# Last third of a graph network layer: gated update, statistics, turn and routing in one stage; routed tiles gather and scatter their own rows

## The chip, the cores and the metric

One core of a Trainium2 chip runs the whole program in one launch. The metric is the device time of that launch in microseconds (us). Five engines matter here: PE (TensorE, matrix products and transposes; its weight loads are listed as PEld), DVE (VectorE), ACT (ScalarE), POOL (GpSimd, which also issues the indirect DMAs) and SP (SyncE, which issues the plain DMAs).

## The reference, cut to what matters

There are 6250 nodes with 256 channels, padded to 49 blocks of 128 nodes. The change touches the end of the third layer and the whole of the fourth:

```python
# third layer, end (spa: one number per node; gate: one row of 256 channels, one graph only)
spa = sigmoid(segment_sum(msg, dst) + gcn_b)
x = x + (xn * spa + xn + xn * gate)          # xn = layernorm(x)
# fourth layer
xf = layernorm(x)
H = gelu(xf @ W1 + b1)                        # 256 -> 1024
probs = softmax(H @ Wg + bg)                  # 1024 -> 8 experts
assign = argmax(probs)
out = x + sum over e of where(assign == e, probs[:, e] * (H @ Wd[e] + bd[e]), 0)
```

The logits need `H` of every node, so `H` is computed twice: once for the routing, in node order, and once for the routed tiles, in expert order.

## The kernel before

`build` strings stages together. A stage is an `nc.Block()` with one instruction stream for each engine, and it ends when all of them have ended, so that two stages never overlap. `st.hand_back()` is a barrier of all engines, a clearing of semaphores, and a second barrier. `NX = 49` is the number of blocks that hold nodes, `NB = 50` the padded number; a window (`WINDOW = 4`) is four blocks, 512 nodes. From the third layer's end on the stages are:

- `combine_and_gate` (line 2183) leaves `x`, its `mean` and `rstd`, the row `gate` (already 1 + gate) and `g`, and `scatter_to_columns` (line 2452) sums the neighbours' values with DVE and PE into `sums`.
- `gated_update` (line 2537): for each block DVE normalises a row block (line 2581), multiplies it by `factor`, which ACT makes from `gate` and `spatial` (lines 2563, 2569), and adds it to `x` (lines 2585, 2587).
- Two stages that load the first weight and its bias (`move`, line 2862; `load_columns`, line 2873).
- `layernorm_stats` (line 132): 50 `bn_stats` (line 147), seven small DVE operations, a square root on ACT, a reciprocal.
- `turn` (line 1443): DVE normalises a block (line 1464), PE transposes it (line 1477), ACT copies it to `xt` (line 1488), two blocks in flight.
- `route_one` (line 2590): for each of 12.5 windows 8 pieces of the hidden layer (`r_ph`, line 2643), Gelu on ACT (line 2677), the product with `Wg` two pieces later (`r_pl`, line 2637), and a small turn of the 8 lines of logits (line 2658). Meanwhile SP loads the eight `Wd` (8 MB).
- `slots` (line 1748): from the picks, the slot of each node in expert order and the expert of each of `T2 = 56` tiles.
- `scatter_rows` (line 1842): DVE normalises each block again (line 1865), POOL scatters it by an indirect DMA (line 1892) to `routed_rows` in DRAM, at the nodes' slots.
- `routed_tiles` (line 2716): 28 steps of two tiles. SP loads the rows (line 2747), PE transposes them in the middle of the step before (line 2777), DVE copies them (line 2831), PE makes the hidden layer (line 2796), ACT the Gelu (line 2820), PE the product with the expert's `Wd` (line 2786), DVE adds `bd` (line 2841), SP stores the result to `routed_y` (line 2754). The order is written by hand, two steps in a loop body.
- `gather_rows` (line 1908): for each block POOL gathers the finished rows (line 1938), DVE adds them, scaled by `share`, to `x` (line 1960). A last stage (`move`, line 2862) writes `x` to `out`.

`slot_tables` (line 1554) is used only by the second layer before the change. It inverts a slot list: for each block DVE makes two one-hot tables (lines 1613, 1615) and PE adds their product to a table (line 1598), from which come `node_at` (which node a slot holds) and `back_at` (where its row goes back; a slot without a node has an address past the end). The second layer's tiles (`mixture_tiles`, line 1978) already gather and scatter with these on POOL (lines 2016, 2022). `clears` (line 2918) zeroes `routed_rows` (7.3 MB) and `placed_values` in DRAM during the sort at the program's start.

Of the kernel before, what the change touches and what calls it, by code (L numbers as in the profile page):

```python
# [27 lines left out]
P = 128  # L28
# [540 lines left out]
def part_tables(nc, st, rows, start, row_no, ident, ones, before, iota_free, iota_part, row_edges, parts, cleared):  # L569
# [3 lines left out]
    with ExitStack() as ctx:  # L573
# [71 lines left out]
        with nc.Block() as block:  # L645
# [43 lines left out]
            def _(sp):  # L689
# [8 lines left out]
                sp.wait_ge(cleared, 32)  # L698
# [744 lines left out]
def turn(nc, st, name, x, affine, xt, ident, scale=None, shift=None):  # L1443


    with ExitStack() as ctx:
        rows = ctx.enter_context(nc.sbuf_tensor(f"{name}_rows", [P, 2, D], F32))
        pt = ctx.enter_context(nc.psum_tensor(f"{name}_pt", [P, 2, 512], F32))
        rows_step = st.sem(f"{name}_rows_step")
        pt_ready = st.sem(f"{name}_pt_ready")  # L1450
        out = st.sem(f"{name}_out")
        steps = len(affine)
        with nc.Block() as block:
            @block.vector
            def _(dve):
                with dve.Fori(0, NB // 2) as h:
                    b = h * 2
                    for k in range(2):
                        dve.wait_ge(pt_ready, b + 1)
                        of = x[:, bass.ds(b + k, 1), :].rearrange("p a d -> p (a d)")  # L1460
                        for n, (mean, rstd) in enumerate(affine):
                            if n:
                                dve.wait_ge(rows_step, (b + k) * steps + n)
                            nc.vector.tensor_scalar(rows[:, k, :], of, mean[:, bass.ds(b + k, 1)], rstd[:, bass.ds(b + k, 1)],
                                                    ALU.subtract, ALU.mult).then_inc(rows_step, 1)
                            of = rows[:, k, :]

            @block.tensor
            def _(pe):
                pe.sem_inc(pt_ready, 1)  # L1470
                with pe.Fori(0, NB // 2) as h:
                    b = h * 2
                    for k in range(2):
                        pe.wait_ge(out, b + 1)
                        pe.wait_ge(rows_step, (b + k + 1) * steps)
                        for c in range(DC):
                            last = nc.tensor.transpose(pt[:, k, c * P:(c + 1) * P], rows[:, k, c * P:(c + 1) * P], ident[:])
                        last.then_inc(pt_ready, 1)
# [1571 lines left out]
```

## Time and profile before

| | us |
|---|---|
| three runs: median (lowest to highest) | 6254.46 (6228.24 to 6257.0) |
| the profiled execution | 6225.37, its span 6223.6 |

| engine | busy us | share of the span |
|---|---|---|
| PE | 3815.5 | 61% |
| DVE | 3955.0 | 64% |
| ACT | 1989.0 | 32% |
| POOL | 2562.1 | 41% |

Such a page is read by stages and not by these shares: the stages run one after another, and each has an engine of its own that it waits for. The table that counts is therefore the view that gives each engine's busy time in chosen stretches, with the boundaries of the stages as cuts.

### The profile page before, as it was taken

Reading aid. Unit: us, or ns where it says so; the run is one execution under the profiler, and the core shown is the slowest. Engines: PE = TensorE matmul, PEld = TensorE weight load, DVE = VectorE, ACT = ScalarE, POOL = GpSimd, SP = SyncE. Lnnn points to the kernel's source line nnn. Section 1 sums busy time; section 2 is a strip of 40 time slices with the busy share of each in tenths; the row PEclk is TensorE's granted clock in tenths of the full one; section 3 lists DMA queues with packets and bytes.
Section 4 is the critical chain, followed back from the end, with each engine's and each line's share of the span. In section 5 each row is a group of like instructions: output and inputs, shape, how many; then the busy total and the mean of one; then the engine's idle time right before and its main releaser. Section 6 shows DMA issues by size and latency. Waiting matters only on the chain. (4 is left out here: it accounts for less than half of the span.)

```text
span 6223.6 us, 68477 instructions
## 1 busy us (share of the span) xinstructions
PE 3815.5 (61%) x15031; PEld 2642.9 (42%) x15033; DVE 3955.0 (64%) x5992; ACT 1989.0 (32%) x7595; POOL 2562.1 (41%) x2660
## 2 busy tenths in 40 slices
PE   5453292666666666666666415479975551994993
PEld 2232182444444444444444213245555551333883
DVE  7888795888888888888876533652227996002001
ACT  1111002555555555555544200313330002221331
POOL 0000387777777777777765530024433000003003
PEclk9776556888888888888876656689995775997996
DMA  4001215888888888888889731121113000101112
GB/s 147 36 31 58 76 36 177 242 241 241 241 241 241 241 241 242 241 240 241 241 212 179 173 97 70 48 100 55 54 54 92 0 0 7 61 0 59 34 34 93
DMA packets 365804, 795.96 MB, mean 128 GB/s; under 512 B 57679, under 2 KB 212580, under 8 KB 364966
## 3 DMA queue, kind: packets, MB, share of 16 engines
q0 software_dynamic: 183056, 588.92, 34.7%
q1 hardware_dynamic: 182686, 206.35, 9.7%
q8 instruction: 23, 0.38, 0.0%
q14 instruction: 39, 0.32, 0.0%
HBM read 641.30 MB, written 153.75 MB: 128 GB/s over the span
## 5 line engine op out<-in xcount | busy, mean ns | idle before, releaser
L1034 POOL DMA_INDIRECT at_kv<-kv_table,at_index x1920 | 1814.5, 945 | 667.2 <-issue 547.8
L1067 PE MATMUL at_sums<-at_weighted,ident 128*128 128x264 f32 x3840 | 1341.8, 509 | 873.4 <-DVE at_weighted L1175 873.0
L1067 PEld LDWEIGHTS at_sums<-at_weighted,ident 128*128 128x128 f32 x3840 | 898.2, 245 | 1288.6 <-DVE at_weighted L1175 1075.8
L1119 ACT ACTIVATE at_state<-at_state,at_fade 128x33 f32<-128x33 f32 x3840 | 870.6, 310 | 141.5 <-DVE at_state L1185 141.5
L1156 DVE TENSOR_TENSOR at_product<-at_kv,at_query 128x1024 f32<-128x1024 f32 x480 | 586.0, 1221 | 300.4 <-DMA at_kv<-kv_table,at_index 296.6
L1163 DVE TENSOR_REDUCE at_score<-at_product 128x32 f32<-128x1056 f32 x480 | 601.5, 1253 | 49.4
L1175 DVE TENSOR_TENSOR at_weighted<-at_kv,at_power 128x1056 f32<-128x1056 f32 x480 | 598.7, 1247 | 0.0
L1058 PE MATMUL at_query<-q_all,ident 128*128 x960 | 356.5, 460 | 88.1 <-PEq L887 76.8
L1110 ACT ACTIVATE at_power<-at_gap 128x32 f32<-128x32 f32 x480 | 96.5, 201 | 863.8 <-DVE at_gap L1169 863.8
L1785 POOL IOTA routed_slots_node<- 128x50 f32 x1 | 0.2, 174 | 798.1 <-ACTq L1782 798.1
L1058 PEld LDWEIGHTS at_query<-q_all,ident 128*128 128x128 f32 x960 | 236.5, 247 | 149.3 <-issue 89.0
L2486 PE MATMUL neighbours_table<-neighbours_heavy,neighbours_low 125*128 125x150 bf16 x1650 | 181.5, 299 | 140.1 <-DVE neighbours_heavy L2524 140.1
L2796 PE MATMUL rt_ph<-rt_xt,routed_w 128*128 128x256 f32 x896 | 229.9, 384 | 29.7 <-ACT rt_hidden L2820 28.7
L2127 PE MATMUL mx_ph<-mixture_w,mx_xt 128*128 x424 | 211.9, 622 | 53.8 <-ACT mx_xt L2045 53.8
L2486 PEld LDWEIGHTS neighbours_table<-neighbours_heavy,neighbours_low 125*128 125x128 bf16 x1650 | 176.0, 134 | 145.6 <-issue 145.6
L417 DVE TENSOR_TENSOR so_keys<-so_keys 128x1024 f32<-128x1024 f32 x171 | 209.5, 1225 | 25.1 <-ACT so_keys L486 19.7
L2022 POOL DMA_INDIRECT mixture_y<-mx_y,back_at x106 | 104.6, 987 | 282.7 <-DVE mx_y L2093 282.7
L2786 PE MATMUL rt_py<-routed_wd,rt_hidden 128*128 x896 | 220.8, 379 | 0.0
L523 POOL IOTA row_no<- 128x50 f32 x1 | 0.2, 189 | 523.2 <-ACTq L520 523.2
L2085 DVE TENSOR_TENSOR mx_raw<-mx_ph,mixture_b 128x512 f32<-128x512 f32 x106 | 73.3, 691 | 219.9 <-PE mx_ph L2127 219.9
L418 DVE TENSOR_TENSOR so_keys<-so_keys 128x1024 f32<-128x1024 f32 x171 | 208.3, 1218 | 0.0
L1185 DVE TENSOR_TENSOR at_state<-at_state,at_sums 128x264 f32<-128x264 f32 x480 | 202.6, 422 | 4.9 <-ACT at_state L1119 4.9
(534 smaller groups left out, 6299.2 us busy)
## 6 DMA issues: line engine op xcount, KB each, us to landing
part_states<-at_state SPq DMA_DIRECT2D x480, 136.0 KB, 3.5
at_kv<-kv_table,at_index POOLq DMA_INDIRECT x1920, 4.0
kv_table<-qkv_kv SPq DMA_DIRECT2D x50, 260.0 KB, 2.1
cg_rows<-mixture_y SPq DMA_DIRECT2D x12, 896.0 KB, 9.2
mixture_w<-in_L_ffn_W SPq DMA_DIRECT2D x16, 512.0 KB, 9.5
routed_wd<-in_L_ffn_Wd SPq DMA_DIRECT2D x8, 1024.0 KB, 12.0
routed_rows<-zero SPq DMA_DIRECT2D x1, 7296.0 KB, 26.9
rt_rows<-routed_rows SPq DMA_DIRECT2D x28, 256.0 KB, 2.7
```

Source lines behind the costliest of these rows:

```text
L417: nc.vector.tensor_tensor(to[:, :, 0, :], *pair, ALU.min).then_inc(exchanged, 1)
L1034: nc.gpsimd.indirect_dma_start(kv[:, u, j, :], None, kv_dram, bass.IndirectOffsetOnAxis(ap=index[:, u, j:j + 1], axis=0)).then_inc(gathere ...
L1058: nc.tensor.matmul(query[:, u % 2, 0:D], ident[:], q_all[:, bass.ds(block_no, 1), :].rearrange("p a d -> p (a d)"), start=True, stop=True) ...
L1067: last = nc.tensor.matmul(to, ident[:], weighted[:, u % RING, j, :], start=(j == 0), stop=(j == QUAD - 1))
L1119: last = nc.scalar.activation(state[:, u % SLOTS, at], state[:, (u - 1) % SLOTS, at], ACT.Copy, scale=fade[:, u % RING, h:h + 1])
L1156: nc.vector.tensor_tensor(product[:, :, :, 0:HD], kv[:, u % RING, :, 0:D].rearrange("p j (h d) -> p j h d", h=HEADS), query[:, v, 0:D].uns ...
L1163: nc.vector.tensor_reduce(score[:, v, 0:QUAD, :].rearrange("p j h -> p (j h)"), product[:].rearrange("p j h d -> p (j h) d"), AX.X, ALU.ad ...
L1175: nc.vector.tensor_tensor(weighted[:, u % RING, :, :].rearrange("p j (h d) -> p j h d", h=HEADS), kv[:, u % RING, :, KW:KVW].rearrange("p ...
L2127: last = nc.tensor.matmul(ph[:, k, :], xt[:, k, c * P:(c + 1) * P], w1_sb[:, bass.ds(e, 1), c, :].rearrange("p a h -> p (a h)"), start=(c ...
L2486: last = nc.tensor.matmul(table[:, 0:WIDE], low[:, u, t, :], heavy[:, u, t, :, :].rearrange("p v n -> p (v n)"), start=False, stop=False)
L2786: last = nc.tensor.matmul(py[:, u, k, 0:D], hidden[:, hc, k * P:(k + 1) * P], wd_sb[:, bass.ds(experts[k], 1), hc, :].rearrange("p a d -> ...
L2796: last = nc.tensor.matmul(ph[:, hc % PH, 0:2 * P], w1_sb[:, c, hc * P:(hc + 1) * P], xt[:, u, c, :], start=(c == 0), stop=(c == DC - 1))
```

## The change

- `gated_update`, the two loading stages, `layernorm_stats`, `turn` and `route_one` become one stage, `update_and_route`. The update takes two DVE operations a block, since `xn`, the normalised `x`, is now made beforehand by ACT, in `scatter_to_columns`. Statistics go by batches of blocks (0 to 4, 4 to 16, 16 to 49), with a square root for each on ACT. PE turns a window's blocks at the seventh hidden piece of the window before, ACT copies them. The loops are written out; 49 blocks are routed instead of 50. SP stores each block's normalised row and its updated `x` side by side to `routed_rows` (a row is now 512 wide, in node order), and issues the `Wd` loads after block 15.
- `slots` is followed by `slot_tables` in place of `scatter_rows`.
- `routed_tiles` moves its DMAs from SP to POOL. Each step has two gathers of rows (`node_at`), two gathers of one number a row (the share), and two scatters of finished rows to `out` (`back_at`, with a bound, so that slots without a node are dropped). The ring of rows is four deep. DVE adds `bd`, then multiplies by the share and adds the row of `x`.
- `gather_rows` and the last store are gone, as is the zeroing of `routed_rows`.
- One `hand_back` moves from behind the update to ahead of it.

```diff
-                sp.wait_ge(cleared, 32)
+                sp.wait_ge(cleared, 16)
...
 def scatter_to_columns(...):
+            @block.scalar
+            def _(act):
+                for b in range(NX):
+                    last = nc.scalar.activation(xn[:, b, :], x[:, b, :], ACT.Identity, bias=nshift[:, b:b + 1], scale=rstd[:, b:b + 1])
...
-def gated_update(...)
-def route_one(...)
+def update_and_route(...):
+    BATCHES = ((0, 4), (4, 16), (16, NX))
...
+                sp.dma_start(bias[:], gcn_b...).then_inc(loaded, 16)
+                sp.dma_start(b1_sb[:], b1...).then_inc(loaded, 16)
+                sp.dma_start(w1_sb[:], w1...).then_inc(loaded, 16)
+                sp.dma_start(wg_sb[:], wg...).then_inc(loaded, 16)
+                sp.dma_start(bg_sb[:], bg...).then_inc(loaded, 16)
+                for b in range(NX):
+                    sp.wait_ge(rows_ready, b + 1)
+                    sp.dma_start(rows_dram[b * P:(b + 1) * P, 0:D], rows[:, b, :]).then_inc(rows_left, 16)
+                    sp.dma_start(rows_dram[b * P:(b + 1) * P, D:2 * D], x[:, b, :]).then_inc(x_left, 16)
+                    if b == 15:
+                        for to, of in experts:
+                            sp.dma_start(to, of).then_inc(fetched, 16)
...
+                    pe.wait_ge(xt_ready, w + 1)
+                    for hc in range(HC):
+                        n = w * HC + hc
+                        if n >= 4:
+                            pe.wait_ge(h_ready, n - 3)
...
+                        if hc == LAG and w > 0:
+                            turn_lines(w - 1)
+                        if hc == TURN_AT and w + 1 < WINDOWS:
+                            turn_rows(w + 1)
...
+                        if hc == TURN_AT and w + 1 < WINDOWS:
+                            spread_x(w + 1)
+                        if (w, hc) == (0, 4):
+                            take_root(1)
+                        if (w, hc) == (2, 3):
+                            take_root(2)
...
+                act.wait_ge(loaded, 80)
+                act.wait_ge(pre_ready, 1)
+                nc.scalar.activation(spatial[:], pre[:], ACT.Sigmoid, bias=bias[:, 0:1]).then_inc(spatial_ready, 1)
+                take_root(0)
+                spread_x(0)
...
+                def update(b):
+                    if b >= 2:
+                        dve.wait_ge(step, 2 * b - 2)
+                    nc.vector.scalar_tensor_tensor(out=scaled[:, b % 2, :], in0=gate[:], scalar=spatial[:, b:b + 1], in1=xn[:, b, :],
+                                                   op0=ALU.add, op1=ALU.mult).then_inc(step, 1)
+                    dve.wait_ge(step, 2 * b + 1)
+                    nc.vector.tensor_tensor(x[:, b, :], x[:, b, :], scaled[:, b % 2, :], ALU.add).then_inc(step, 1)
+                    dve.wait_ge(step, 2 * b + 2)
+                    nc.vector.bn_stats(stats[:, b, :], x[:, b, :]).then_inc(measured, 1)
...
+                for n, (lo, hi) in enumerate(BATCHES):
+                    for b in range(done, hi):
+                        update(b)
+                    moments(n)
+                    done = min(hi + 2, NX)
+                    for b in range(hi, done):
+                        update(b)
+                    invert(n)
+                    for b in range(lo, hi):
+                        norm(b)
...
 def routed_tiles(...):
+    DEEP = 4
...
-            @block.sync
-            def _(sp):
-                def fetch(s, u):
-                    sp.dma_start(rows[:, u, :, :], tiles[:, bass.ds(s * 2, 2), :]).then_inc(came[u], 16)
...
+            @block.gpsimd
+            def _(pool):
...
+                def store(s):
+                    pool.wait_ge(y_ready, s * 2 + 6)
+                    for k in range(2):
+                        i = s * 2 + k
+                        nc.gpsimd.indirect_dma_start(
+                            out, bass.IndirectOffsetOnAxis(ap=back_at[:, i:i + 1], axis=0),
+                            y[:, s % 2, k, :], None, bounds_check=N - 1, oob_is_err=False).then_inc(y_left[s % 2], 16)
+                for s in range(DEEP):
+                    fetch(s)
+                pool.wait_ge(share_at_ready, 1)
+                pool.wait_ge(moved, 32)
+                for s in range(DEEP):
+                    fetch_factor(s)
+                for s in range(STEPS):
+                    store(s)
+                    if s + DEEP < STEPS:
+                        fetch(s + DEEP)
+                        fetch_factor(s + DEEP)
...
                     for k in range(2):
-                        nc.vector.tensor_tensor(y[:, u, k, :], py[:, u, k, 0:D], bd_sb[...], ALU.add).then_inc(y_ready, 1)
+                        nc.vector.tensor_tensor(plus[:, k, :], py[:, u % 2, k, 0:D], bd_sb[...], ALU.add).then_inc(plus_ready, 1)
+                    for k in range(2):
+                        dve.wait_ge(plus_ready, s * 2 + k + 1)
+                        nc.vector.scalar_tensor_tensor(out=y[:, u % 2, k, :], in0=plus[:, k, :], scalar=factor[:, u, k:k + 1],
+                                                       in1=rows[:, u, k, D:2 * D], op0=ALU.mult, op1=ALU.add).then_inc(y_ready, 1)
...
 def build(nc, a, out):
+        update_and_route(...)
+        slots(nc, st, "routed_slots", [pick], [slot], [spare], expert_of, ones, iota_part, before, T2)
+        slot_tables(nc, st, "routed_tables", [slot], T2, node_at, back_at, iota_free, stores, moved)
+        routed_tiles(...)
```

## Rows read from the trace of the kernel before

**Rows 1.** Busy time by stage: stretch, length, PE, PEld, DVE, ACT, POOL, granted clock, DMA.
```profile
5137.90:5291.40 153.50, 27.17 (x100) 17.87 (x100) 98.29 (x261) 43.15 (x103) 0.00 (x0) 0.51 0.03 8
5291.40:5575.50 284.10, 284.08 (x664) 89.04 (x664) 2.11 (x11) 74.68 (x108) 0.00 (x0) 0.99 0.10 33
5575.50:5589.00 13.50, 13.43 (x57) 7.40 (x56) 0.19 (x1) 4.46 (x9) 0.00 (x0) 1.00 0.00 1
...
5612.30:5690.10 77.80, 1.10 (x5) 0.74 (x5) 20.52 (x50) 0.00 (x0) 57.67 (x98) 0.50 0.25 89
5690.10:6127.50 437.40, 407.75 (x1900) 349.55 (x1900) 39.83 (x83) 138.90 (x252) 0.00 (x0) 1.00 0.10 32
6127.50:6223.60 96.10, 0.00 (x0) 0.00 (x0) 23.78 (x50) 0.00 (x0) 57.19 (x98) 0.51 0.44 136
```
**Rows 2.** Timeline of DVE (start, length, idle before): a stage's start with and without hand_back.
```profile
4814.73 0.12 DVE L2502 MEMSET neighbours_zero<- 128x75 uint32 x1 [1.87 <-PEq L97]
...
5137.93 0.21 DVE L2575 TENSOR_TENSOR gu_pre<-neighbour_sums,g 128x50 f32<-128x50 f32 x1 [0.62 <-PEq L2479]
```
**Rows 3.** Timeline of DVE in combine_and_gate: two blocks' starts, first and last small operation.
```profile
4747.62 0.99 DVE L2390 SCALAR_TENSOR_TENSOR x<-cg_rows,share,x 128x256 f32<-128x256 f32 x2
...
4748.98 0.99 DVE L2390 SCALAR_TENSOR_TENSOR x<-cg_rows,share,x 128x256 f32<-128x256 f32 x2
...
4751.84 0.17 DVE L2401 TENSOR_TENSOR mean<-stats 128x7 f32<-128x7 f32 x1
...
4753.07 0.17 DVE L2407 SCALAR_TENSOR_TENSOR rstd<-cg_spread,rstd 128x7 f32<-128x7 f32 x1
```
**Rows 4.** Timeline of ACT in the first window of route_one: the table load and a Gelu.
```profile
5295.31 1.28 ACT L2677 ACT_TABLE_LOAD   x1 [6.57 <-PE r_ph L2643]
...
5305.43 0.69 ACT L2677 ACTIVATE r_hidden<-r_ph,routed_b 128x512 f32<-128x512 f32 x1 [2.18 <-PE r_ph L2643]
```
**Rows 5.** Groups by line from 4300 us on: busy us, mean ns, idle before and its releaser.
```profile
L2061 ACT COPY mx_hidden_t<-mx_pt 128x512 f32<-128x512 f32 x72 | 40.8, 567 | 0.6 <-PE mx_pt L2137 0.6
...
L1477 PE MATMUL turn_third_pt<-ident,turn_third_rows 128*128 128x128 f32 x100 | 27.2, 427 | 124.2 <-DVE turn_third_rows L1464 124.2
...
L1464 DVE TENSOR_SCALAR turn_third_rows<-x,mean,rstd 128x256 f32 x50 | 18.4, 410 | 27.2 <-PE turn_third_pt L1477 26.4 <-PEq L1470 0.9
```
**Rows 6.** Instructions of one tile, second layer's slot_tables: ns min/median/max, first and last start.
```profile
L1613 DVE TENSOR_SCALAR mixture_tables_low_hot<-iota_free,mixture_tables_low,mixture_tables_value x98: 329/342/346, 4072.5 to 4115.4; 128x128 f32<-128x128 f32 x98
```
**Rows 7.** Timeline of all engines behind it: the second layer's tiles start.
```profile
4120.36 0.98 POOL L2016 DMA_INDIRECT mx_rows<-mixture_rows,node_at  x1 [49.24 <-SPq L2010]
4121.65 0.96 POOL L2016 DMA_INDIRECT mx_rows<-mixture_rows,node_at  x1 [0.30 <-issue]
...
4123.31 0.66 PE L2118 MATMUL mx_px<-ident,mx_rows 128*128 128x128 f32 x2 [6.90 <-DMA mx_rows<-mixture_rows,node_at]
```
**Rows 8.** Timeline of all engines in routed_tiles: first transposes, a later step's, the last addition.
```profile
5687.96 1.09 PE L2777 MATMUL rt_px<-ident,rt_rows 128*128 128x128 f32 x4 [86.29 <-DMA rt_rows<-routed_rows]
...
6072.78 0.60 PE L2777 MATMUL rt_px<-ident,rt_rows 128*128 128x128 f32 x4
...
6126.74 0.76 DVE L2841 TENSOR_TENSOR rt_y<-rt_py,routed_bd 128x256 f32<-128x256 f32 x2 [14.37 <-PE rt_py L2786]
```
**Rows 9.** DMA issues on the page: engine, count, median us from issue to landing.
```profile
at_kv<-kv_table,at_index POOLq DMA_INDIRECT x1920, 4.0
```
**Rows 10.** DMA issues from 4850 us on, in the same columns.
```profile
routed_w<-in_L_ffn_W SPq DMA_DIRECT2D x1, 1024.0 KB, 4.8
...
routed_rows<-routed_scatter_rows,routed_scatter_index POOLq DMA_INDIRECT x49, 2.4
routed_gather_rows<-routed_y,routed_gather_index POOLq DMA_INDIRECT x49, 2.8
```
**Rows 11.** DVE's waits from 50 to 250 us, where the zeroing lies: total us, times, longest.
```profile
DVE raw_src L404 <- DMA raw_dst<-in_dst: 14.1, 1, 14.1
DVE so_keys L428 <- PE so_turned L471: 4.2, 2, 2.1
```

More of the change, by code:

```diff
@@ L2559, in _, with take_root, spread_x @@
             @block.scalar
             def _(act):
-                act.wait_ge(loaded, 16)
+                def take_root(n):
+                    lo, hi = BATCHES[n]
+                    act.wait_ge(var_ready, n + 1)
+                    nc.scalar.activation(root[:, lo:hi], rstd[:, lo:hi], ACT.Sqrt).then_inc(rooted, 1)
+                def spread_x(w):
+                    wide = len(blocks_of(w)) * P
+                    act.wait_ge(turned, w + 1)
+                    if w >= 2:
+                        act.wait_ge(h_product, (w - 1) * HC)
+                    for c in range(DC):
+                        last = nc.scalar.copy(xt[:, w % 2, c, 0:wide], px[:, c, 0:wide])
+                    last.then_inc(xt_ready, 1)
@@ L2688, in _ @@
+                take_root(0)
+                spread_x(0)
+                for w in range(WINDOWS):
+                    window(w)
                 act.wait_ge(shift_ready, 1)
@@ L2840, in step @@
                     for k in range(2):
[L2841 removed]
+                        nc.vector.tensor_tensor(plus[:, k, :], py[:, u % 2, k, 0:D],
                                                 bd_sb[:, bass.ds(experts[k], 1), :].rearrange("p a d -> p (a d)"),
[L2843 to L2847 removed]
@@ L2855, in move @@
+                copy_xt(0, 0, first=True)
+                for u in range(DEEP):
+                    step(u, u, 0, first=True)
+                with dve.Fori(1, STEPS // DEEP - 1) as v:
+                    for u in range(DEEP):
+                        step(v * DEEP + u, u, v)
+                for u in range(DEEP):
+                    step(STEPS - DEEP + u, u, STEPS // DEEP - 1, more=u < DEEP - 1)
 def move(nc, st, name, pairs):
@@ L3030, in build @@
-        move(nc, st, "result", [(out[0:FULL * P, :].rearrange("(b p) d -> p b d", p=P), x[:, 0:FULL, :]),
-                                (out[FULL * P:N, :], x[0:TAIL, FULL, :])])
+        xn = sb(late, "xn", [P, NX, D])
+        gate = sb(late, "gate", [P, D])
+        dis, g = sb(late, "dis", [P, NB]), sb(late, "g", [P, NB])
+        sums, node_shift = sb(late, "neighbour_sums", [P, NB]), sb(late, "node_shift", [P, NB])
+        with ExitStack() as edges:
+            lo_twice, hi_twice = sb(edges, "lo_twice", [RP, RE, 2], BF16), sb(edges, "hi_twice", [RP, RE, 2], BF16)
+            weight = sb(edges, "weight", [RP, RE])
+            combine_and_gate(nc, st, y_dram, share, x, mean, rstd, stats, degree, row_edges, a["L1_gnn_w1"], a["L1_gnn_b1"],
+                             a["L1_gnn_w2"], a["L1_gnn_b2"], a["L1_gnn_gcn_w"], scratch["rows"], scratch["cols"], placed_dram,
+                             g_dram, ones, before, ident, gate, dis, g, node_shift, lo_twice, hi_twice, weight, xn)
+            st.hand_back()
+            scatter_to_columns(nc, st, "neighbours", weight, lo_twice, hi_twice, iota_free, sums, x, xn, rstd, node_shift)
```

603 lines of the change are left out of this document (216 added, 387 removed).

## Prediction

> **What bounds the kernel now.** The change leaves all up to the end of `scatter_to_columns` alone, but for one DMA in the sort, so I read the last 1086 us only. The first view is the busy time by stage, cut at the stages' ends [rows 1]. It shows two kinds of stage. In the routing windows (5291.4 to 5575.5) and in the routed tiles (5690.1 to 6127.5) PE is busy 284.08 of 284.1 and 407.75 of 437.4 us, at a granted clock of 0.99 and 1.00, that is at its upper level of 2.4 GHz: only less PE work shortens them. In the three others PE hardly works: 153.5 us of update, loads, statistics and turn; 77.8 us of scattering the rows; 96.1 us of gathering and storing. DVE is busy 98.29 us in the first of these, POOL 57.67 and 57.19 us in the last two. A microsecond removed in those three ends up in the time, as each stage ends before the next begins. The page's chain of waits ends in the gather, as it must, and names nothing more.
>
> **The change, part by part.** Seven terms, against the span of 6223.6.
>
> *Start of the routing.* Before, the first window starts 153.5 us after the update began [rows 1]. After, it needs only four blocks. `hand_back` now stands ahead of this stage: DVE's idle time is 1.87 us with it and 0.62 without [rows 2], so +1.25. ACT waits for all five loads before the sigmoid: four short issues, and the 1 MB weight, which landed in 4.8 us alone [rows 10]; with 1.6 us of issues and some queueing, 7 us, where the update before waited for one small load. Everything behind that wait is late by it: sigmoid, DVE's updates, PE, which waits for the same count. Then DVE: an update is two two-input operations and a `bn_stats`, as in `combine_and_gate`, which starts a block every 1.36 us (4747.62 to 4748.98), and a small operation of a chain takes 0.2 (1.23 us from first to seventh) [rows 3]. So 0.3 sigmoid, 4 updates 5.4, moments 1.4, two more updates 2.7 (they hide the square root and its table), reciprocal 0.2, four norms at 0.41 [rows 5] 1.6, the last transposes about 1.7, two ACT copies of 0.57 [rows 5] 1.2, handover 0.3: 14.8. Sum 1.25 + 7 + 14.8 = 23.1 us in place of 153.5: **-130.4**. Bounds: 20, if the loads land as one does alone, to 38, if they queue threefold.
>
> *Windows.* Twelve windows of 512 columns stay, 284.1 us. Added to PE are 8 transposes in each of eleven windows and 2 in one. Four take 0.60 us in the steady tiles [rows 8], so 1.2 a window: **+13**. Bounds: 0, if the record overstates what a pipelined transpose occupies, to the case where PE also stands still for ACT's two copies, 1.2 more plus handover of 1.3 each window: +43. I take 13: the copies lie beside the last hidden piece and three logit products, and ACT idles 2.18 us before each Gelu of 0.69 [rows 4]. The square roots for batches two and three stand inside windows 0 and 2 and cost ACT two table loads of 1.28 us each time [rows 4], 2.8 us with the root; a Gelu that is late by that is needed only two pieces later, some 5.7 us, so they cost nothing.
>
> The Trainium skill speaks against that last step: "ScalarE: Activation LUTs", section "What ACT_TABLE_LOAD costs", adds a drain of about 1.38 us to the load of 1.28 us that the trace shows [rows 4]. By it a window's interruption would be 5.5 us instead of 2.8, just within the slack; the sum would grow by 1 us at most.
>
> *Do the blocks arrive in time?* DVE's whole list is 49 updates (66.6), moments (4.2), 49 norms (20): about 98 us after the updates began, and PE takes 24.8 a window. Blocks 4 to 7 are normed some 3 us before PE wants to turn them (ACT's second root, not DVE, is last there); blocks 16 to 19 are wanted 116 us in and are ready at 87. So DVE is hidden behind PE. SP's 98 stores and 8 MB of weights have 300 us. The last window has one block for two: 13.5 [rows 1] becomes about 10.5, **-3** (0 to -5); one copy of logits less, -0.2. ACT's 49 rows in `scatter_to_columns` take some 25 us beside 320 us of DVE work there: 0.
>
> *Slots to the first tile product.* 77.8 us before [rows 1]. After: `slot_tables` for 49 pairs. The second layer's 98 pairs took 42.9 us, 0.44 each [rows 6]: 21.6; with start and first operations 1.4, and 5.0 from the last pair to POOL's first DMA (4115.4 to 4120.36 [rows 6, 7]), 28.0. Gather: PE started 2.95 us after one DMA's start there; here two of them, the second 1.29 later [rows 7], with rows of twice the bytes (+0.6): 4.8. Transposes, copy and first product 2.1 (5687.96 [rows 8] to 5690.1). Sum 34.9: **-42.9**. Bounds 31 to 42 (both one-hots end to end). The share's address and its gathers follow on POOL, behind eight row gathers, and are needed only at step 0's end.
>
> *Tiles.* PE's work is the same, 28 steps of 15.6 us. POOL now issues six indirect DMAs a step at 1.29 [rows 7] = 7.7 us. It stands in `store` until DVE has finished the step; fetches four steps ahead are queued behind that, with three steps of time. DVE has two more operations of 0.49 [rows 3] in an engine that is 9% busy, and PE waits for its result one step later. **0**. Bounds: -3 to +34 (rival B).
>
> *End.* 96.1 us before [rows 1]. After: two more DVE operations 1.0, two issues 2.3, landing 2.4 [rows 10]: **5.8**, so **-90.3** (-86 to -92).
>
> *Zeroing DMA.* DVE's only waits in that stretch are for the edges, loaded ahead of it, and for PE's sort turns [rows 11]: 0, within 1 either way.
>
> Sum: -130.4 + 13 - 3 - 0.2 - 42.9 + 0 - 90.3 = -253.8. The span becomes 5969.8 and the profiled execution, 1.8 more, 5971.6. That execution is 29 below the median of the runs shown, which is the measure: 6254.46 - 253.8 = 6000.7. **I forecast 6000.**
>
> **The rivals.** *A, the windows don't overlap with the turn*, so the change doesn't do what it says: PE waits each window for ACT's copies. +30 on the sum, 6030. For it: the turn is placed in a late piece, only one and a half pieces before the window ends. Against: ACT's idle times [rows 4].
>
> *B, POOL's landings are paid one after another in the tiles.* If each of six DMAs had to land (2.8 us [rows 10]) before the next went on, a step would be 16.8 for 15.6: +34, 6034. For it: the kernel before shows no six mixed gathers and scatters in one step. Against: the second layer's gathers go out 1.29 apart, long before landing [rows 7]. The Trainium skill, "DMA: Bandwidth & Descriptors", section "Anatomy of one DMA — SWDGE (gpsimd) path", puts a fixed 2.0 us on each DMA of this path, whatever its size, which speaks against gathering 512 bytes of shares at a time. By it six serial DMAs and their bytes would be about 13.8 us, under the step still.
>
> *C, slower than before.* The same place with a larger price: bounded scatters or gathers of single numbers that hold POOL itself until they land. With 0.95 of issue and the 4.0 us landing of the attention's gathers [rows 9] six cost 29.7 a step, 28 x 14.1 = +395: 6396. It turns the result round from 4.1 us for a DMA on (253.8 / 28 = 9.1 on 15.6, by six). Against: all POOL rows show about 1 us.
>
> *D, the start starves*: the batches hand over late, PE stands in windows 0 and 3 and its clock falls to 1.2 GHz (0.50 to 0.51 in the idle stages [rows 1]; transposes 427 ns there [rows 5]) for one window: up to +25, 6025.
>
> **How the numbers follow.** Forecast 0.80, A 0.07, B 0.05, C 0.02, D 0.06. Bounds: all good ends together give -280 (5974), the bad ones of start, windows, tables and end -195 (6060). The runs shown reach 26 below their median, which the result may repeat; so the range is 5950 to 6060, and rivals A, B and D lie in it. About 0.5%, 31 us, is what a measurement of this kernel can tell from no change. Faster: all but C and an unforeseen stall, 0.97; same 0.01; slower 0.02.
>
> **What would show it.** Right: first product of the routing about 23 us after the sums' last reduction; windows 24.8 us apart with PE busy throughout; 35 us from the last operation of `slots` to the first tile product; steps of 15.6; under 7 us after the last DVE operation. Wrong: PE idle before each window's first product, waiting for ACT (A); POOL busy through whole steps, DVE waiting for shares or for `y_left` (B, C); a PE clock below 1 after the first window (D).

## The result and the profile after

The kernel after takes **5982.52 us** (median of 4 runs, 5964.1 to 5999.77) against 6254.97 (4 runs, 6228.24 to 6257.0): ratio **0.9573**, 95% interval 0.9528 to 0.9619. Forecast: 6000, range 5950 to 6060. The times of both kernels stand on two levels some 30 us apart (before 6228 and 6254 to 6257, after 5964 to 5968 and 5997 to 6000); the last two experiments show where that comes from. Level against level the change is worth 255 to 264 us, and the two profiled executions, both on the lower level, differ by 6223.6 - 5966.1 = 257.5. The forecast's sum was 253.8.

Busy time by stage of the kernel after, cut at the same kinds of ends as [rows 1]: stretch, length, PE, PEld, DVE, ACT, POOL (instructions), granted clock, DMA share, GB/s.

```profile
5137.90:5159.74 21.84, 2.21 (x9) 1.47 (x9) 13.07 (x41) 2.94 (x6) 0.00 (x0) 0.61 0.30 82
5159.74:5449.89 290.15, 290.15 (x754) 98.94 (x754) 68.78 (x185) 92.47 (x138) 0.00 (x0) 0.99 0.22 71
5449.89:5458.26 8.37, 8.28 (x57) 5.84 (x56) 0.00 (x0) 3.58 (x9) 0.00 (x0) 1.00 0.00 0
5458.26:5480.90 22.64, 3.42 (x6) 1.47 (x6) 15.86 (x44) 2.17 (x3) 0.31 (x2) 0.61 0.00 0
5480.90:5514.69 33.79, 22.25 (x103) 21.71 (x103) 25.03 (x118) 0.00 (x0) 5.86 (x8) 0.50 0.21 64
5514.69:5954.34 439.65, 408.02 (x1900) 350.11 (x1900) 61.11 (x138) 138.97 (x252) 156.44 (x161) 1.00 0.16 46
5954.34:5966.10 11.76, 0.00 (x0) 0.00 (x0) 0.78 (x2) 0.00 (x0) 1.97 (x2) 0.67 0.01 0
```

The first line answers to the 153.50 of [rows 1], the fifth to 77.80, the last to 96.10. PE is busy through the windows, 290.15 of 290.15, though DVE now updates the other 45 blocks beside it (68.78). The sums' reduction starts at 5137.67 here and at 5137.0 in before: up to there the two executions differ by 0.7 us.

The start, from the timeline of all engines:

```profile
5137.67 0.31 DVE L2359 TENSOR_REDUCE neighbour_sums<-neighbours_table 128x50 f32<-128x150 f32 x1 [5.34 <-PE neighbours_table L2322]
5139.27 0.21 DVE L2571 TENSOR_TENSOR ur_pre<-neighbour_sums,g 128x50 f32<-128x50 f32 x1 [1.29 <-PEq L97]
...
5145.91 0.34 ACT L2527 ACTIVATE ur_spatial<-ur_pre,ur_bias 128x50 f32<-128x50 f32 x1 [305.09 <-DMA ur_bg<-in_L_ffn_bg]
...
5146.36 0.49 DVE L2542 SCALAR_TENSOR_TENSOR ur_scaled<-gate,ur_spatial,xn 128x256 f32<-128x256 f32 x1 [6.62 <-ACT ur_spatial L2527]
...
5147.68 0.47 DVE L2542 SCALAR_TENSOR_TENSOR ur_scaled<-gate,ur_spatial,xn 128x256 f32<-128x256 f32 x1
...
5156.37 2.21 PE L2445 MATMUL ur_px<-ident,xn 128*128 128x128 f32 x8 [18.82 <-DVE xn L2568]
...
5159.74 1.22 PE L2471 MATMUL ur_ph<-ur_xt,routed_w 128*128 128x512 f32 x1 [1.16 <-ACT ur_xt L2502]
```

ACT's sigmoid waits for the last of the five loads, 6.6 us after DVE's first operation, and DVE waits for it (6.62). From there everything is work: updates 1.32 us apart, transposes, then the wait of 1.16 us for ACT's copies.

The turn inside a window, PE's timeline, and a root inside a window, ACT's:

```profile
5203.33 1.09 PE L2445 MATMUL ur_px<-ident,xn 128*128 128x128 f32 x8
5204.26 1.88 PE L2471 MATMUL ur_ph<-ur_xt,routed_w 128*128 128x512 f32 x4
...
5172.63 0.69 ACT L2512 ACTIVATE ur_hidden<-ur_ph,routed_b 128x512 f32<-128x512 f32 x1 [2.25 <-PE ur_ph L2471]
5173.34 1.28 ACT L2494 ACT_TABLE_LOAD   x1
5174.63 0.21 ACT L2494 ACTIVATE ur_root<-rstd 128x12 f32<-128x12 f32 x1
5175.48 1.28 ACT L2512 ACT_TABLE_LOAD   x1 [0.64 <-PE ur_ph L2471]
5176.77 0.69 ACT L2512 ACTIVATE ur_hidden<-ur_ph,routed_b 128x512 f32<-128x512 f32 x1
```

No idle time stands before the piece that follows the transposes, nor before the next window's first product, at 5208.75: ACT's copies are covered. The windows are on average 24.12 us long ((5449.89 - 5184.57) / 11; the first 24.83). The root interrupts ACT for 3.45 us, from 5173.32 to 5176.77, 0.64 of it a wait for PE.

From the slots to the tiles, all engines, and the end:

```profile
5507.62 1.00 POOL L2641 DMA_INDIRECT xn<-routed_rows,routed_node_at  x1 [25.91 <-SPq L2633]
...
5512.64 1.08 PE L2685 MATMUL rt_px<-ident,xn 128*128 128x128 f32 x4 [8.59 <-DMA xn<-routed_rows,routed_node_at]
...
5953.58 0.76 DVE L2752 TENSOR_TENSOR rt_plus<-rt_py,routed_bd 128x256 f32<-128x256 f32 x2 [13.65 <-PE rt_py L2694]
...
5955.92 0.98 POOL L2656 DMA_INDIRECT out<-rt_y,routed_back_at  x1 [12.92 <-DVE rt_y L2757]
5957.20 0.98 POOL L2656 DMA_INDIRECT out<-rt_y,routed_back_at  x1 [0.30 <-issue]
```

A step of the tiles, all engines, and two groups of that stretch (busy us, mean ns, idle before and its releaser); the last line is the kernel before, from its page:

```profile
5641.01 1.89 PE L2704 MATMUL rt_ph<-rt_xt,routed_w 128*128 128x256 f32 x8
...
5642.19 1.28 ACT L2728 ACT_TABLE_LOAD   x1 [3.04 <-PE rt_ph L2704]
5643.49 0.84 ACT L2728 ACTIVATE xn<-rt_ph,routed_b 128x256 f32<-128x256 f32 x2
...
5644.01 1.13 PE L2704 MATMUL rt_ph<-rt_xt,routed_w 128*128 128x256 f32 x4 [1.11 <-ACT xn L2728]
...
L2656 POOL DMA_INDIRECT out<-rt_y,routed_back_at x54 | 54.6, 1010 | 239.6 <-DVE rt_y L2757 229.8 <-issue 9.7
...
L2728 ACT ACT_TABLE_LOAD x28 | 35.9, 1283 | 138.2 <-PE rt_ph L2704 138.2
...
L2796 PE MATMUL rt_ph<-rt_xt,routed_w 128*128 128x256 f32 x896 | 229.9, 384 | 29.7 <-ACT rt_hidden L2820 28.7
```

POOL, with six indirect DMAs a step, still waits 229.8 us for DVE: it is 8 us a step ahead. But PE stands once a step, 1.11 us, behind a table load of ACT, in all 28 steps. The kernel before has this wait too (28.7 us in 28 steps); the 29.65 us between 437.4 and PE's 407.75 in [rows 1] are almost all that, and the prediction passed over them.

### The profile page after: what moved, and what is told of

Its sections match the earlier page's. It is cut to its first block and busy times, and to the rows that moved or that the text cites. A ratio compares the mean times of both kernels' runs of the same rounds, so it can differ in the third digit from the quotient of the medians.

```text
span 5966.1 us, 66755 instructions
## 1 busy us (share of the span) xinstructions
PE 3811.0 (64%) x15126; PEld 2656.6 (45%) x15127; DVE 3939.5 (66%) x6016; ACT 1989.5 (33%) x7576; POOL 2612.9 (44%) x2634
## 5 line engine op out<-in xcount | busy, mean ns | idle before, releaser
L1110 ACT ACTIVATE at_power<-at_gap 128x32 f32<-128x32 f32 x480 | 96.5, 201 | 865.6 <-DVE at_gap L1169 865.6
L2704 PE MATMUL rt_ph<-rt_xt,routed_w 128*128 128x256 f32 x896 | 230.1, 385 | 31.6 <-ACT xn L2728 30.6
L417 DVE TENSOR_TENSOR so_keys<-so_keys 128x1024 f32<-128x1024 f32 x171 | 209.5, 1225 | 26.0 <-ACT so_keys L486 20.7
L2694 PE MATMUL rt_py<-routed_wd,xn 128*128 x896 | 220.8, 379 | 0.0
```

The lines of the kernel that those rows point to most:

```text
L417: nc.vector.tensor_tensor(to[:, :, 0, :], *pair, ALU.min).then_inc(exchanged, 1)
L2694: last = nc.tensor.matmul(py[:, u % 2, k, 0:D], hidden[:, hc, k * P:(k + 1) * P], wd_sb[:, bass.ds(experts[k], 1), hc, :].rearrange("p a d ...
L2704: last = nc.tensor.matmul(ph[:, hc % PH, 0:2 * P], w1_sb[:, c, hc * P:(hc + 1) * P], xt[:, u % 2, c, :], start=(c == 0), stop=(c == DC - 1))
```

## The experiments

Two levels of the whole time blur single runs, and chips differ by some 13 us ahead of the changed part. So I compare **stage lengths in the traces**, all from the start of the sums' reduction, cut alike: to the first product of the routing, to the last addition of the logits' bias (last `ur_lines` or `r_lines`), to the `CAST` that writes the slots, to the first tile product, to DVE's last addition of `routed_bd`, to the span's end. Where what was expected names a whole span, only its differences can be held against these lengths.

| kernel | start | windows | pick, slots | to tile product | tiles | end | sum |
|---|---|---|---|---|---|---|---|
| before | 154.4 | 297.6 | 21.3 | 79.8 | 437.0 | 96.5 | 1086.6 |
| after | 22.0 | 298.6 | 20.7 | 35.7 | 439.2 | 12.2 | 828.4 |
| e1 gather at end | 22.5 | 298.7 | 20.8 | 35.8 | 439.2 | 95.7 | 912.7 |
| e2 old tail | 22.3 | 299.1 | 20.7 | 79.7 | 439.3 | 96.0 | 957.1 |
| e3 one batch | 79.2 | 299.5 | 20.8 | 35.6 | 437.2 | 12.2 | 884.5 |
| e4 turn at end | 22.2 | 314.8 | 20.7 | 35.5 | 439.3 | 12.1 | 844.6 |
| e5 ACT step out | 22.1 | 299.2 | 20.8 | 35.6 | **402.6** | 12.1 | 792.4 |
| e6 and early loads | **16.0** | 298.7 | 20.7 | 35.6 | **402.6** | 12.1 | **785.7** |
| e7 turn twice | 23.8 | 306.7 | 20.7 | 35.7 | 441.1 | 12.2 | 840.2 |
| e8 more POOL work | 22.0 | 299.2 | 20.7 | 35.6 | 439.2 | 14.2 | 830.9 |
| e9 e6 and filled pause | 16.0 | 298.6 | 20.7 | 35.7 | 402.5 | 12.2 | 785.7 |
| e10 after and filled pause | 22.1 | 298.8 | 20.7 | 35.7 | 439.3 | 12.1 | 828.7 |

Where an edit doesn't touch a stage, its length repeats within about 1 us (tiles within 2.2): that is the resolution.

### e1: the finished rows are not scattered by the tiles

```
-    nc.gpsimd.indirect_dma_start(out, bass.IndirectOffsetOnAxis(ap=back_at[:, i:i + 1], axis=0), y[:, s % 2, k, :], ...)
+    sp.dma_start(y_tiles[:, s * 2:s * 2 + 2, :], y[:, s % 2, :, :]).then_inc(y_left[s % 2], 16)
...
+    gather_rows(nc, st, "routed_gather", routed_y, [spare], [routed_share], x, xn)
+    move(nc, st, "result", ...)
```

> The kernel after, but its tiles store plain y rows (the sum with the bias, without share and residual) with one DMA of SyncE a step, no share is gathered, and the gather of rows into x and the store of the result stand behind the tiles as in the kernel before. Theory (the scatter out of the tiles is worth the whole old end and costs the tiles nothing): tiles 437 to 440 us as in both kernels, from the last tile product to the span's end 96 us again in place of 11.8, so the span is 5966 + 84 = 6050, within 3. Rival (six indirect DMAs a step cost the tiles something): the tiles are shorter by 5 us or more than the 439.65 of after, and the gain of the end is smaller by that.

Measured: end 95.7, tiles 439.2 as in after, sum +84.3. Busy time of its tiles (columns as above):

```profile
5559.00:5999.10 440.10, 408.07 (x1900) 349.65 (x1900) 39.80 (x83) 138.93 (x252) 47.24 (x51) 1.00 0.16 47
```

POOL has 47 us of work in the tiles in place of 156, DVE 40 in place of 61, and the tiles are no shorter. The factor gathers, scatters and extra DVE operations cost nothing that this resolution can tell.

### e2: only the first part of the change

```
-        slot_tables(nc, st, "routed_tables", [slot], T2, node_at, back_at, iota_free, stores, moved)
-        routed_tiles(nc, st, rows_dram[1], share_dram, out, ...)
+        scatter_rows(nc, st, "routed_scatter", x, ((mean, rstd),), [slot], slot_rows, xn, late_loads, fetched)
+        routed_tiles(nc, st, slot_rows, routed_y, ...)
+        gather_rows(nc, st, "routed_gather", routed_y, [spare], [routed_share], x, xn)
+        move(nc, st, "result", ...)
...
-            clears = [placed_dram.rearrange(...)]
+            clears = [slot_rows, placed_dram.rearrange(...)]
```

> Only the first part of the change is kept (update, statistics, turn and routing as one stage); the rows are scattered into slots, streamed by tile, gathered at the end and stored as in the kernel before, and the zeroing DMA for the slots is back. Theory (the three parts of the change add up, each in its own stage): start of the routing 21.8 and windows 290 as in after; slots' end to the first tile product 77.8 in place of 33.8 (+44); end 96 in place of 11.8 (+84); span 5966 + 128 = 6094, within 5. Rival (the parts share a cost, as the row stores with x beside the row, or the zeroing in the sort): one of the stages ahead of the slots differs from after by over 3 us.

Measured: 79.7 in place of 35.7, 96.0 in place of 12.2, sum +128.7, the rest as in after. So the parts simply add: the start's part, 132.4 us; gathering by tables, 44.0; scattering from the tiles, 83.8. The zeroing DMA, back in this kernel, costs nothing that can be told: the attention's first fold of a state starts at 1047.1 us in it and in before, and at 1046.5 to 1048.7 in the ten kernels that lack the DMA.

### e3: all blocks in one batch

```
-    BATCHES = ((0, 4), (4, 16), (16, NX))
+    BATCHES = ((0, NX),)
```

> The kernel after with all 49 blocks in one batch: all are updated and measured before the first is normed. Theory (the first window needs four blocks, and the other 45 lie beside PE): the start grows from 21.8 by 43 more updates of 1.31 us (six are done by then in after), a little less for the two updates that hide the root, to 78 us (75 to 81); the windows stay at 290 or lose up to 5 us with two root loads less; span 6017 to 6024. Rival (what shortened the start is that the four stages became one, without their loads and handovers, and not the batches): the start grows by under 15 us. It also says how much of the 131 us comes from each.

Measured: start 79.2 (+57.2), windows 299.5. Busy time of the two stretches:

```profile
5153.70:5232.60 78.90, 2.21 (x9) 1.48 (x9) 67.06 (x171) 2.98 (x6) 0.00 (x0) 0.51 0.08 23
5232.60:5532.10 299.50, 299.44 (x810) 105.01 (x810) 11.98 (x38) 90.48 (x141) 0.00 (x0) 0.99 0.21 69
```

The 132.4 us of the start are 57.2 from the batches, which move DVE's 45 other blocks beside PE (compare DVE's 11.98 here in the windows with 68.78), and 75.2 from making one stage of the update, the loads, the statistics and the turn. In these 75.2 DVE's work is also 31.2 us less (98.29 in [rows 1], 67.06 here): ACT makes the first normalised rows a stage earlier, and part of the second normalisation stands in the windows. How the rest divides no run tells.

### e4: no overlap of the turn with the window

```
                     for hc in range(HC - LAG, HC):
                         logit_part(hc)
+                    if w + 1 < WINDOWS:
+                        turn_rows(w + 1)
...
-        TURN_AT = 6
+        TURN_AT = 7
```

> The kernel after, but PE turns the blocks of the next window behind the last logit product of this one, and ACT copies them after its last Gelu. Theory (in after the transposes and both copies are covered by a hidden piece and three logit products): PE now stands in each of eleven windows for two copies of 1.07 us and two handovers, 2.5 us, and pays the transposes unpipelined, some 0.6 more: windows 24.1 become 27.2 (26.6 to 28), the stretch of windows 290 becomes 324, span 6000. That is the price of rival A of the prediction. If the cover were worth nothing the windows would stay within 0.3 us of 24.1.

Measured: windows 314.8, +16.2, **half of what I expected**. The trace of it, the end of its first window:

```profile
5193.77 1.10 PE L2445 MATMUL ur_px<-ident,xn 128*128 128x128 f32 x8
5194.90 1.07 ACT L2502 COPY ur_xt<-ur_px 128x512 f32<-128x512 f32 x2 [2.95 <-PE ur_px L2445]
...
5196.03 1.55 PE L2471 MATMUL ur_ph<-ur_xt,routed_w 128*128 128x512 f32 x3 [1.16 <-ACT ur_xt L2502]
```

The row with 1.07 us is for x2, both copies; I had taken it for each. PE idles 1.16 us a window, 12.8 in eleven. Most of the rest of the 16.2 is the transposes, which no product overlaps any more: 1.10 to their end where the next product of after starts 0.93 behind the first. So PE does wait for ACT when the turn stands last, as rival A says, but the price, given as 30 on the sum, is 16.

### e5: one step ahead of ACT's loop

```
-                with act.Fori(0, STEPS) as s:
-                    for hc in range(HC):
-                        ...
+                def step(s):
+                    for hc in range(HC):
+                        ...
+                step(0)
+                with act.Fori(1, STEPS) as s:
+                    step(s)
```

> The kernel after, with ACT's first step in the tiles written ahead of its loop (the loop runs over the other 27). In both kernels ACT loads its table once in each of 28 steps, 1.28 us, and PE stands 1.1 us a step. Theory (the load comes from the loop's first activation, whose table isn't known at the loop's head; one step ahead of it makes it known): one load, tiles from 439.2 to 439.2 - 27 x 1.1 = 409.5 us, the stretch from the sums' reduction to the end from 828.4 to 798.5. Rival (PE's 1.1 us a step is the handover of the transposed rows or of the result and only coincides with the load): the load goes and the tiles stay above 435. If the load stays in the loop, nothing changes.

Measured: tiles 402.6, **-36.6**; ratio to before 0.9554 (0.9521 to 0.9587, 4 runs). The groups of its tiles:

```profile
L2704 PE MATMUL rt_ph<-rt_xt,routed_w 128*128 128x256 f32 x896 | 223.8, 383 | 1.2 <-DVE rt_xt L2743 1.0 <-ACT xn L2728 0.2
...
L2728 ACT ACT_TABLE_LOAD x1 | 1.3, 1283 | 56.0 <-PE rt_ph L2704 56.0
```

One table load in place of 28, and PE's idle time before these products falls from 31.6 us to 1.2. In the loop the load stood behind ACT's wait for the product, where nothing covers it (5642.19 above). The gain is 1.36 us a step (36.6 / 27), not the 1.11 of the idle row: 30.4 us are idle time, and the same 896 products also show 6.3 us less busy time (230.1 in after). Around a wait their records are longer (1.13 for four that take 1.03 elsewhere).

### e6: the same, and four loads of the routing issued a stage earlier

The first part of the diff stands in `scatter_to_columns`, the others in `update_and_route`; the loads' issues are taken out there.

```
+            @block.sync
+            def _(sp):
+                for to, of, slow in loads:
+                    sp.dma_start(to, of, allow_slow_non_contiguous=slow).then_inc(brought, 16)
+                sp.wait_ge(brought, 16 * len(loads))
...
-                pe.wait_ge(loaded, 80)
+                pe.wait_ge(loaded, 16)
...
-                act.wait_ge(loaded, 80)
                 act.wait_ge(pre_ready, 1)
```

> The step ahead of ACT's loop as before, and four of the routing's five loads (bias, b1, Wg, bg) issued in scatter_to_columns; the 1 MB weight is still loaded in the routing, and only PE waits for it. Theory (ACT's sigmoid waits 5 to 6 us for loads that could have come earlier): sigmoid 2.6 us behind the start of the sums' reduction in place of 8.2 and the first product at 16.5 in place of 22.0; the stretch is 828.4 - 30 - 5.5 = 793, and the whole time lies 293 us below before's: ratio 0.953. Rival: the 1 MB weight then is last for PE's first transposes and the start stays within 2 us of 22.0.

Measured: sigmoid 2.1 us behind the reduction (8.2 before), start 16.0, sum **785.7**, 42.7 under after; 5943.17 us median (6 runs), ratio to before **0.9518** (0.9488 to 0.9548). Its start:

```profile
5172.22 0.34 ACT L2526 ACTIVATE ur_spatial<-ur_pre,ur_bias 128x50 f32<-128x50 f32 x1 [299.97 <-DVE ur_pre L2571]
...
5182.68 2.21 PE L2445 MATMUL ur_px<-ident,xn 128*128 128x128 f32 x8 [12.69 <-DVE xn L2567]
```

The sigmoid now waits for DVE, and PE for DVE's norms, not for the 1 MB weight.

### e7: each transpose twice

```
-                    for c in range(DC):
+                    for c in [c for again in range(2) for c in range(DC)]:
```

> The kernel after, with the transposes of each group of four blocks issued twice (16 in place of 8 in a window). Theory (in a running stream a transpose adds 0.07 us, as the 0.57 us by which the windows of after are longer than those of before say): windows 298.6 + 11 x 0.57 = 305, with the second set in the start another 1 us. Rival (a transpose costs what its record says, 1.09 us for eight, and the windows of after saved the rest elsewhere): 298.6 + 12 = 311.

Measured: windows 306.7, +8.1, or 0.74 us on average for eight more transposes; start +1.8. Between the two, nearer to the theory. PE's timeline shows the set of sixteen and what follows it, then the head of a steady window of the kernel before, then of after:

```profile
5235.90 1.97 PE L2445 MATMUL ur_px<-ident,xn 128*128 128x128 f32 x16
5237.70 1.88 PE L2471 MATMUL ur_ph<-ur_xt,routed_w 128*128 128x512 f32 x4
...
5316.54 3.70 PE L2643 MATMUL r_ph<-xt_third,routed_w 128*128 x8
5320.17 1.05 PE L2658 MATMUL r_pt<-ident,r_lines 8*128 8x8 f32 x8
...
5323.07 1.02 PE L2637 MATMUL r_pl<-r_hidden,r_wg 128*8 128x512 f32 x2
...
5184.57 5.42 PE L2471 MATMUL ur_ph<-ur_xt,routed_w 128*128 128x512 f32 x12
5189.91 1.03 PE L2462 MATMUL ur_pl<-ur_hidden,ur_wg 128*8 128x512 f32 x2
5190.87 1.05 PE L2451 MATMUL ur_pt<-ident,ur_lines 8*128 8x8 f32 x8
```

Eight take 0.93 from their start to the next product's (5203.33 to 5204.26), sixteen 1.80: 0.87 for eight more, and the ten windows after the first are that much longer (25.05 us against 24.18). The average of 0.74 is lower only because e7's first window is shorter than that of after, 24.07 us against 24.83: behind the longer set its first twelve products take 5.42 us, not 7.05.

Against [rows 1] the windows of after are only 6.05 us longer (290.15 against 284.1). A steady window takes 24.18 us ((5426.37 - 5184.57) / 10), one of before 23.55 ((5575.55 - 5316.54) / 11), so eight transposes cost 0.63 net and not 0.93. The two traces show where 0.32 came back. The piece behind the transposes takes 1.81 us to the next start in place of 1.92, 0.11 less. And the small turn of the logits' lines has moved: in before it cuts the first three hidden pieces apart, and they and it take 6.53 us (5316.54 to 5323.07); in after it stands behind the first logit product, and the same work takes 5.34 + 0.98 = 6.32, 0.21 less. This second edit rides along in the change, and neither the prediction nor a run priced it by itself.

### e8: twice the work on POOL

```
+                def again(s):
+                    pool.wait_ge(again_came, s * 96)
+                    for k in range(6):
+                        nc.gpsimd.indirect_dma_start(spare[:, k:k + 1], None, share_dram, ...).then_inc(again_came, 16)
```

> The kernel after, with six more gathers of single numbers in each of 24 steps of the tiles (12 indirect DMAs a step in place of 6), into a place that nobody reads. Theory (only the issue of about 1.25 us counts, landings overlap, and POOL has 8 us to spare in a step): POOL works 15 us of 15.7, the tiles stay at 439, at most +5. Rival (a landing of 2.4 us or more is paid for each): a step grows to 12 x 2.4 = 29 us, tiles +300. Between them: the wait of the extra gathers for those of the step before is never late.

Measured: tiles 439.2, unchanged; end +2.0. Groups of its tiles, POOL:

```profile
L2656 POOL DMA_INDIRECT rt_again<-routed_shares,rt_share_at x144 | 136.4, 947 | 43.9 <-issue 43.6 <-DVE rt_y L2767 0.3
L2664 POOL DMA_INDIRECT out<-rt_y,routed_back_at x54 | 54.6, 1011 | 59.2 <-DVE rt_y L2767 34.4 <-issue 24.8
```

With 12 indirect DMAs in each of 24 steps POOL is busy for 292.7 us, issues fill most of the rest, and its wait for DVE shrinks from 229.8 to 34.4: now it is nearly full, and still only the issue counts, not the landing. This refutes rivals B and C in their mechanism and says how far off they were: a second set of six is free; a third, 7.5 us more a step, would not be by this count. The 2.0 us of the end lie behind the issue of the last scatter (10.9 us to the span's end, 8.9 in after); why is not settled.

### e9 and e10: the two levels of the time

The edit stands in `route_two`, the routing of the second layer ("the first layer's" in what was expected), ahead of all that the change touches; e9 has it on top of e6, e10 on top of after.

```
                 pe.sem_inc(line_turned, 2)
+                for again in range(5):
+                    nc.tensor.matmul(pl[:, 1, 0:2 * P], ident[:, 0:EX], xt[:, 0, 0:2 * P], start=True, stop=True)
                 pe.wait_ge(loaded, 32)
```

> The version with the step ahead of ACT's loop and the early loads, and in the first layer's routing (which the change doesn't touch) five extra products ahead of PE's wait for its two loads; their result is overwritten. The whole times of every kernel here stand on two levels some 29 us apart, and the profiles show where: the 100 products of this routing begin behind a pause of 3.2 us and take 38 us at a granted clock of 1.00 or 66 us at 0.50, in the same code. Theory (PE's pause ahead of them decides whether the clock rises): with the pause filled by about 2 us of products all six runs lie on the lower level, 5928, and the ratio to before is 0.950 or less. Rival (the state lies elsewhere, and the pause doesn't decide it): both levels are seen again, 5928 and 5957, and the median stays near 5943.

> The kernel after with nothing changed but the five extra products ahead of PE's wait for loads in the first layer's routing. Theory (the pause decides the clock of that routing): all runs on the lower level, 5963 to 5972, none near 5997. Rival (the five low runs of the kernel with all edits were luck, at some 45% a run 2 in 100, or come from another edit of it): about half the runs near 5997.

Measured: e9, all five runs between 5927.62 and 5934.19, median **5931.41**, ratio to before **0.9495** (0.9469 to 0.9522). e10, all five between 5981.0 and 5985.22, where before stands at 6239 to 6241 and 6267 to 6270 on the same chip: this chip is some 12 us slower in each kernel, so my absolute numbers missed by 9 to 22, and there is **one level** where before has two. The products of `ro_pl`, from the answers for that tile (ns min/median/max, first and last start): after, e6, and the last two lines e10.

```profile
L1627 PE MATMUL ro_pl<-xt_first,ro_w x100: 378/379/635, 4005.4 to 4043.2; 128*8 x96, 128*8 128x256 f32 x4
```
```profile
L1627 PE MATMUL ro_pl<-xt_first,ro_w x100: 594/634/634, 4006.3 to 4072.6; 128*8 x96, 128*8 128x256 f32 x4
```
```profile
L1629 PE MATMUL ro_pl<-xt_first,ro_w x100: 379/379/383, 4019.5 to 4055.4; 128*8 x96, 128*8 128x256 f32 x4
L1624 PE MATMUL ro_pl<-xt_first,ident x10: 531/634/634, 4015.3 to 4019.1; 128*8 128x256 f32 x10
```

From the first start to the last these products take 37.8 us in after and 66.3 in e6: 28.5 us, the distance of the levels. In after the granted clock is 0.50 over the first eight products and 1.00 from 4009.6 on, in e6 0.50 to the end, with PE busy throughout in both. PE's timeline at the first product shows the pause ahead of it, of e5 (upper level of the clock), e6 (lower) and e9:

```profile
4008.29 3.53 PE L1627 MATMUL ro_pl<-xt_first,ro_w 128*8 128x256 f32 x8 [3.22 <-DMA ro_bias<-in_L_ffn_br]
```
```profile
4006.31 3.58 PE L1627 MATMUL ro_pl<-xt_first,ro_w 128*8 128x256 f32 x8 [3.21 <-DMA ro_bias<-in_L_ffn_br]
```
```profile
4007.59 4.34 PE L1624 MATMUL ro_pl<-xt_first,ident 128*8 128x256 f32 x10 [1.55 <-PEq L1457]
```

The same pause of 3.2 us was followed by either level, and the upper one also came behind 3.7 and 3.9 us (before and e2): the length alone doesn't decide it. With the extra products, which cut the pause to 1.55 us and run at 0.50 themselves, all hundred real ones ran at 1.00 in both traces, and ten runs of ten had the shorter time; of the 60 runs of all kernels without them, 26 had. At that rate ten of ten by chance would come twice in ten thousand times (an estimate, 0.43 to the tenth power). The extra products end later than the former pause did, so some 0.8 us is paid for them (from the end of PE's transposes before the pause to the last of the hundred 41.7 us, against 41.0 in after and 40.8 in e5), against 29 us in more than half of the runs. Whether the shorter pause or the added work ahead of the first real product does it, no run tells apart; nor is it shown what keeps the clock low in one run and not in the next.

## Why the prediction was right, and where it was not

- **Start, -130.4.** 21.8 against the 23.1 of the forecast. Load wait and the updates' pitch (1.31 against 1.36) were right within 0.5 us each; the range's upper end of 38 was far off. What the step didn't ask is whether the loads must wait there: e6 takes 6 us out.
- **Windows, +13.** *Mis-sized*: +6 (290.15 against 284.1). The term took 0.60 for four transposes from their record, 1.2 for eight. The eight of this stage have a record of 1.09, but the next product starts after 0.93; eight more cost 0.87 (e7). The term also left out that the small turn of the logits' lines moves: with that and a shorter next piece a window grew by 0.63.
- **The square roots, 0.** Right: an interruption of 3.45 us, the 2.8 forecast and 0.64 of waiting for PE's product, and PE never idle. The drain that the Trainium skill ("ScalarE: Activation LUTs", section "What ACT_TABLE_LOAD costs") adds isn't in this trace: the load starts 0.02 us after the Gelu before it ended (5173.34), and the root 0.01 after the load. The measurement decides: by the page's 2.66 us twice, the interruption would be 5.5 (an estimate from that page).
- **Blocks in time (rival D), last window, picks.** The blocks came in time: clock 0.99 and PE busy from the first window on. The last window was *mis-sized*: 8.4 where 10.5 was said, -5.1 for -3, just outside its bound of -5. The picks took 22.6 against 23.1.
- **Slots to tiles, -42.9.** 33.8 against 34.9, shown to be this part's alone by e2 (+44.0). Inside it the gather was as sized: 5.0 us from POOL's first issue to PE's transposes, against 4.8.
- **Tiles, 0.** +2.25, within its bounds. e1 and e8 show no part of POOL's or DVE's new work in it; between untouched tiles the same 2 us come and go (437.2 in e3), and their cause is open. The step of the prediction that misread something is here, without effect on its sum: of the tiles too, with PE busy 407.75 of 437.4 us, it says "only less PE work shortens them". Of the missing 29.65, 28.7 were a wait for ACT, and it could be taken out (e5, -36.6).
- **End, -90.3.** *Mis-sized*: 5.8 against 11.8 (-84.3 in place of -90.3). Operations, issues and landing were as priced, but the span of after goes on for some 6 us behind the last landing (5957.20 + 2.4 to 5966.1), which the term set at nothing.
- **Zeroing, 0.** Right, by e2, within the 1 us that runs differ by.
- **The sum.** -253.8 against -257.5. It is this close by luck, since two misses cancel, windows 7 too dear and end 6 too cheap, and start, last window, picks and tables, each 0.5 to 2 too dear and 5 together, stand against the tiles, 2 too cheap. The median came 18 under the forecast since two of its four runs were on the lower level; the runs of before had one in four. Against the upper level, 5997 and 5999.8, the forecast of 6000.7 is off by 1 to 4.
- **Rivals.** A: refuted, since PE never waits for the copies in after; made to happen (e4), it costs 16, not 30. B, C: refuted by POOL's wait of 229.8 us and by e8. The landings themselves are long: median 2.6 us for the single numbers, 3.5 for the rows, 2.4 for the scatter, and they overlap, so nobody pays them one by one. The Trainium skill ("DMA: Bandwidth & Descriptors", section "Anatomy of one DMA — SWDGE (gpsimd) path") gives a fixed 2.0 us and bytes at 436 GB/s. That would be 2.0, 2.6 and 2.3 us (estimates from that page): the scatter agrees, the two gathers take 0.6 and 0.9 longer, and here the measurement decides. D: refuted, as said.

## What to carry to other kernels

When stages run one behind the other, price a fusion by the stage table: what the narrow stages lasted, less the little that the next stage needs before it can start, and add what stays at both seams, first loads and the program's close. An engine that is 93% busy in a stage isn't the stage's floor: ask what the other 7% wait for, every time; here it was a table load that ACT's loop repeated each time round, and one step written ahead of the loop removed it and 8% of the stage. When times come in two levels, look in two traces for the stage that differs before taking a median of both.

## What was not expected of the hardware

- A loop of one activation function loaded its table each time round (28 x 1.283 us); with a step ahead of the loop, once. The second layer's tile loop, which has such a step, loads it once too. That the load's place comes from how the loop is translated is the likely reason, and not shown.
- The same 100 products took 38 us, at a granted clock of 1.00 from the ninth or so on, or 66 us at 0.50 to the end with PE busy throughout, behind the same 3.2 us of idle PE; with extra products in that pause the time was the shorter one in ten of ten.
- An indirect DMA of single numbers occupies POOL as long as one of 2 KB rows: 944 against 976 ns; the scatter took 1010. A second set of six a step was free.
